# One adaLN block on 8 cores: normalisations split between two engines, stages and clock fillers reordered

**Trace summary.** The page is one execution under the profiler, slowest core; times in us unless marked ns, Lnnn a source line. Parts: engine busy times, 40 slices in busy tenths (PEclk is TensorE's granted clock), DMA queues, the critical chain, the costliest instruction groups (busy, mean ns, idle before and its releaser), DMA issues.

```text
span 131.6 us, 4364 instructions; the slowest of 8 cores (127.4 to 131.6 us)
## 1 busy us (share of the span) xinstructions
PE 114.5 (87%) x1591; PEld 75.4 (57%) x1591; DVE 90.8 (69%) x203; ACT 68.8 (52%) x130; POOL 32.1 (24%) x61
## 2 busy tenths in 40 slices
PE   0695689999998999999969699999999779799970
PEld 0254247889896686464534335554868344389970
DVE  5566999368996789596517464643498999887672
ACT  3711580896559995852565257427341762356600
POOL 5655600000000091000059970000000308200060
PEclk9999999999999999995999999999999999999998
DMA  1999999988766200000074000000000000000027
GB/s 27 161 274 310 303 296 316 390 300 301 145 118 107 46 18 5 0 5 3 17 188 132 11 2 5 5 5 5 0 2 0 0 0 0 0 0 5 0 83 235
DMA packets 10900, 12.57 MB, mean 96 GB/s; under 512 B 1968, under 2 KB 7808, under 8 KB 10880
## 3 DMA queue, kind: packets, MB, share of 16 engines
q1 hardware_dynamic: 10880, 12.30, 32.8%
HBM read 5.79 MB, written 1.05 MB: 52 GB/s over the span
## 4 chain that ended last, share of the span: by engine, by line
PE 69%; DVE 8%; issue 6%; DMA 6%; ACT 5%; SPq 2%; POOL 1%; DVEq 1%; ACTq 0%; POOLq 0%
PE ps L844 13%; PE ps L1090 8%; PE ps L1025 8%; DMA w_gt<-in_L_attn_Wgt 6%; PE ps L1101 6%; PE ps L933 4%; PE ps L1060 4%; PE ps L1010 4%; PE ps L1050 4%; PE ps L1080 3%; DVE x_buf L1207 3%; ACT k_buf L786 2%; PE ps L896 2%; PE ps L1075 2%; PE ps L993 2%
## 5 line engine op out<-in xcount | busy, mean ns | idle before, releaser
L1368 DVE TENSOR_TENSOR x_buf<-ps,x_buf 128x512 f32<-128x512 f32 x16 | 11.1, 691 | 14.0 <-PE ps L1025 11.6
L756 ACT ACTIVATE x_buf<-ps,kv_scale_log 128x512 f32<-128x512 f32 x16 | 11.0, 685 | 11.5 <-PE ps L1010 11.5
L830 PE MATMUL ps<-chunk_keep 128*128 128x512 bf16 x35 | 9.7, 428 | 4.5 <-DVE chunk_keep L1169 4.5
L1025 PE MATMUL ps<-q_masked,k_buf 64*64 64x256 f32 x128 | 11.9, 425 | 1.2 <-issue 1.2
L419 POOL TENSOR_TENSOR q_masked<-k_buf 128x512 f32<-128x512 f32 x2 | 2.8, 1408 | 29.2 <-ACT k_buf L786 29.2
L607 POOL COPY chunk_decay<-h_buf 128x224 f32<-128x224 f32 x4 | 2.2, 589 | 29.2 <-ACT h_buf L739 29.2
L830 PEld LDWEIGHTS ps<-chunk_keep 128*128 128x128 bf16 x35 | 3.7, 107 | 9.4 <-issue 7.0
L852 PE MATMUL ps<-ident,x_buf 128*128 128x128 f32 x32 | 5.3, 283 | 4.1 <-DVE x_buf L1207 4.1
L1129 PE MATMUL ps<-q_masked,w_fk 128*128 128x512 f32 x16 | 7.3, 601 | 0.9 <-DVE q_masked L1411 0.9
L1256 DVE TENSOR_SCALAR arg_rhs<-mask_rhs,head_bias 128x512 bf16<-128x512 bf16 x16 | 6.3, 412 | 2.1 <-POOL head_bias L553 2.1
L1060 PE MATMUL ps<-x_buf,v_pairs 64*32 64x64 f32 x512 | 7.6, 228 | 0.0
(11 more groups left out here) (191 smaller groups left out, 292.4 us busy)
## 6 DMA issues: line engine op xcount, KB each, us to landing
q_masked<-state SPq DMA_DIRECT2D x1, 2048.0 KB, 11.7
q_masked<-state SPq DMA_DIRECT2D x2, 1024.0 KB, 10.6
wmod_or_x<-in_L_wmod SPq DMA_DIRECT2D x4, 256.0 KB, 6.6
q_masked<-late SPq DMA_DIRECT2D x16, 64.0 KB, 2.6
wmod_or_x<-in_L_attn_x SPq DMA_DIRECT2D x8, 128.0 KB, 2.5
out<-k_buf SPq DMA_DIRECT2D x3, 256.0 KB, 3.0
x_buf<-in_L_attn_x SPq DMA_DIRECT2D x2, 256.0 KB, 4.4
x_buf<-in_L_attn_x SPq DMA_DIRECT2D x1, 512.0 KB, 8.3
```

The lines of the kernel that those rows point to most:

```text
L756: a.activation(probs[e][:, u % 2, :], bank(e, 2), ACT.Exp, scale=1.0 / GATE_NORM, bias=kv_scale_log[e][:, t:t + 1]).then_inc(decay_ready[e ...
L830: mm(dst, chunk_keep[:, 0:P], chunk_keep[:], start=True, stop=True)
L1025: last = mm(bank(e, r)[chunk_rows(c), 0:SCORE_COLS].rearrange("p (h n) -> p h n", h=GROUP), kT[e][chunk_rows(r), half, cols], q_masked[e][ ...
L1368: v.tensor_tensor(part, scores_of(e), part, ALU.mult).then_inc(probs_ready[e], 1)
```

**Old kernel.**

| what | before |
|---|---|
| time, median of 2 runs | 133.01 us (132.67 to 133.34) |
| the profiled execution's own time | 133.1 us |
| its span, slowest core | 131.6 us |
| span of the eight cores | 127.4 to 131.6 us |
| mean granted TensorE clock of the cores | 0.942 to 0.985 |
| busy: TensorE, VectorE, ScalarE, GpSimd | 87%, 69%, 52%, 24% of the span |
| chain that ended last, TensorE's share | 69% |
| SyncE's issues of the query rows, element 0 and 1 | 30.37 to 36.87 us, 37.72 to 43.57 us |
| SyncE's first six issues of the decay rows | 43.72 to 48.20 us |

**Computes.**

```python
mod = (_silu(L0_c) @ L0_wmod).reshape(L0_c.shape[0], 6, 1, -1)
sa, ca, ga, sb, cb, gb = (mod[:, 0], mod[:, 1], mod[:, 2], mod[:, 3], mod[:, 4], mod[:, 5])
ga = (2 * (ga >= 0) - 1) * jnp.maximum(jnp.abs(ga), 0.25)
gb = (2 * (gb >= 0) - 1) * jnp.maximum(jnp.abs(gb), 0.25)
h = _layernorm(x, axis=-1) * (1 + ca) + sa
x = x + ga * _L0_attn_ref(h, ...)
h = _layernorm(x, axis=-1) * (1 + cb) + sb
x = x + gb * _L0_ffn_ref(h, ...)
...
# in _L0_attn_ref: q, k, v = rmsnorm(x @ Wq), rmsnorm(x @ Wk), rmsnorm(x @ Wv); g = x @ Wg
# gt = log_sigmoid(x @ Wgt) / 16; o = chunk_gate_retention(q, k, v, gt, 64)
# returns (silu(g) * rmsnorm(o)) @ Wo
# in _L0_ffn_ref: xr, xk mix x with the token before it (mu_r, mu_k)
# returns sigmoid(xr @ W_r) * (square(relu(xk @ W_k)) @ W_v)
```

**Change tried.** VectorE now normalises tiles 0 and 1 and ScalarE tiles 2 and 3, with a bias (minus mean times reciprocal deviation) that VectorE makes first. TensorE's transposes wait for the two engines by semaphores of their own. All five lists are put in another order; of these, the parts below are shown. The fillers around the second normalisation stand in five groups of three in place of one of five and one of ten. Two waits are added, one on the last exponents ahead of each filler group and one on GpSimd's constants in the key tokens.

```diff
         sync=[
-            ("queries", 0), (("decay_parts", 6), 1), ("queries", 1), (("query_rows", 0), 0), (("query_rows", 0), 1),
-            (("query_rows", 1), 0), (("query_rows", 1), 1), (("attention_out", 0), 0), (("attention_out", 0), 1),
+            (("decay_parts", 6), 1), (("query_rows", 0), 0), (("query_rows", 0), 1), ("queries", 0), ("queries", 1),
+            (("attention_out", 0), 0), (("query_rows", 1), 0), (("query_rows", 1), 1), (("attention_out", 0), 1),
             ("ffn_out", 0), ("ffn_out", 1)],
...
+            ("norm1", 0), ("normalize1", 0), ("modulate1", 0), (("round_weights", 0), 0), ("norm1", 1), ("normalize1",
+            1), (("round_weights", 1), 0), ("modulate1", 1), (("round_weights", 3), 0), ("decay_logits", 1), ("queries",
+            0), (("round_weights", 2), 0), ("keys", 1), ("queries", 1), ("keys", 0), (("value_copies", 0), 0),
+            (("value_copies", 1), 0), (("value_copies", 0), 1), (("value_copies", 1), 1), ("key_tails", 0),
...
+            ("silu_table", 0), ("gates", 0), ("kv_copies", 1), ("gates", 1), ("exp_table", 0), (("exponents", 0), 0),
+            ("raw_gates", 0), ("query_eps", 1), (("exponents", 0), 1), (("exponents", 1), 0), ("query_eps", 0),
+            (("exponents", 1), 1), (("exponents", 2), 0), (("exponents", 2), 1), (("exponents", 3), 0), ("gate_copies",
+            1), (("exponents", 3), 1), (("exponents", 4), 0), (("heads_out", 0), 0), (("exponents", 4), 1),
...
+            (("heads_out", 1), 0), (("heads_out", 1), 1), (("head_norm", 1), 0), (("head_norm", 1), 1), ("norm2", 0),
+            ("normalize2", 0), ("modulate2", 0), ("norm2", 1), ("normalize2", 1), (("relu", 0), 0), (("relu", 1), 0),
+            ("modulate2", 1), ("sigmoid", 0), (("split_operand", 0), 1), (("split_operand", 1), 1), (("split_operand",
+            2), 0), (("relu", 0), 1), (("relu", 1), 1), (("split_operand", 3), 0), (("split_operand", 2), 1),
+            (("split_operand", 3), 1), ("sigmoid", 1)],
         tensor=[
...
-            (("attend", 7), 1), (("attention_out", 0), 0), (("attention_out", 1), 0), (("head_norm", 1), 1),
-            (("keep_clock", 5), 0), (("attention_out", 0), 1), (("attention_out", 1), 1), ("modulate2", 0),
-            (("keep_clock", 10), 0), ("modulate2", 1), ("ffn_keys", 0), ("ffn_keys", 1), ("receptance", 0),
-            ("receptance", 1), ("ffn_out", 0), ("ffn_out", 1)],
...
+            (("cross", 7), 0), (("head_eps", 1), 0), (("attend", 7), 0), (("cross", 7), 1), (("head_eps", 1), 1),
+            (("attend", 7), 1), (("head_norm", 1), 0), (("head_norm", 1), 1), (("attention_out", 0), 0),
+            (("attention_out", 1), 0), (("attention_out", 0), 1), (("attention_out", 1), 1), (("keep_clock", 3), 0),
+            ("modulate2", 0), (("keep_clock", 3), 1), (("keep_clock", 3), 2), (("keep_clock", 3), 3), (("keep_clock",
+            3), 4), ("ffn_keys", 0), ("modulate2", 1), ("receptance", 0), ("ffn_keys", 1), ("receptance", 1),
+            ("ffn_out", 0), ("ffn_out", 1)],
...
-            (("arg_constants", 0), 0), ("norm1_stats", 0), ("logit_weights", 0), (("arg_constants", 1), 0), ("norm1",
-            0), ("first_modulation", 0), ("norm1_stats", 1), (("round_weights", 0), 0), ("norm1", 1), ("modulate1", 0),
-            (("arg_constants", 2), 0), (("round_weights", 1), 0), (("arg_constants", 3), 0), ("modulate1", 1),
...
+            ("norm1_stats", 0), ("norm1", 0), ("first_modulation", 0), (("arg_constants", 0), 0), (("arg_constants", 1),
+            0), ("logit_weights", 0), ("norm1_stats", 1), (("arg_constants", 2), 0), (("round_weights", 0), 0),
+            ("norm1", 1), ("modulate1", 0), (("round_weights", 1), 0), ("head_constants", 0), ("modulate1", 1),
+            (("arg_constants", 3), 0), (("round_weights", 3), 0), ("decay_logits", 1), (("decay_parts", 0), 1),
+            (("decay_parts", 1), 1), (("arg_constants", 4), 0), (("decay_parts", 2), 1), (("decay_parts", 3), 1),
+            (("decay_parts", 4), 1), (("arg_constants", 5), 0), (("decay_parts", 5), 1), (("round_weights", 2), 0),
+            (("arg_constants", 6), 0), (("arg_constants", 7), 0), (("decay_parts", 6), 1), (("value_copies", 0), 0),
+            (("value_copies", 1), 0), ("key_tokens", 0), ("query_sums", 1), ("query_sums", 0), (("value_copies", 0), 1),
+            ("key_tokens", 1), ("scale_logs", 0), (("value_copies", 1), 1), ("key_scale", 0), (("arg_constants", 8), 0),
+            ("query_decays", 0), (("arg_constants", 9), 0), (("arg_constants", 10), 0), (("arg_constants", 11), 0),
...
+            (("chunk_states", 1), 1), (("probs", 0), 1), (("probs", 1), 0), (("arg_constants", 13), 0),
+            (("arg_constants", 14), 0), ("raw_gates", 0), (("arg_constants", 15), 0), (("probs", 1), 1), (("probs", 2),
+            0), ("gate_signed", 0), ("query_eps", 0), (("probs", 2), 1), ("query_eps", 1), (("probs", 3), 0), (("probs",
+            3), 1), (("probs", 4), 0), (("heads_out", 0), 0), (("probs", 4), 1), (("heads_out", 0), 1), (("probs", 5),
...
+            1), 0), (("head_norm", 1), 1), (("add_input", 0), 0), (("add_input", 1), 0), (("norm2_stats", 0), 0),
+            (("norm2_stats", 1), 0), (("add_input", 0), 1), ("norm2", 0), (("add_input", 1), 1), (("norm2_stats", 0),
+            1), (("norm2_stats", 1), 1), ("token_shift", 0), (("mix", 0), 0), (("mix", 1), 0), ("norm2", 1), (("mix",
+            2), 0), (("mix", 3), 0), (("ffn_squares", 0), 0), (("ffn_squares", 1), 0), ("token_shift", 1), (("mix", 0),
...
+            def normalize(e, src, norm):
+                act.wait_ge(nbias_ready[e], norm)
+                for t in range(TILES // 2, TILES):
+                    a.activation(z[e][:, t, :], src[:, t, :], ACT.Identity, scale=rstd[e][:, t:t + 1],
+                                 bias=norm_bias[e][:, t:t + 1]).then_inc(z_ready_act[e], 1)
+
+            def normalize1(e):
+                normalize(e, x_buf[e], 1)
+
+            def normalize2(e):
+                act.wait_ge(x1_ready[e], 2)
+                normalize(e, x1[e], 2)
+
...
             def transposes(e, src, first_bank, before):
                 for t in range(TILES):
-                    pe.wait_ge(z_ready[e], before + t + 1)
+                    if t < TILES // 2:
+                        pe.wait_ge(z_ready[e], before + t + 1)
+                    else:
+                        pe.wait_ge(z_ready_act[e], before + t - TILES // 2 + 1)
                     for half in range(HALVES):
...
             def modulate2(e):
-                transposes(e, z[e], 2, TILES)
+                transposes(e, z[e], 2, TILES // 2)
 
             def keep_clock_here(_, count):
+                pe.wait_ge(decay_ready[B - 1], HALVES * TILES)
                 keep_clock(count, bank(1, 2))
...
             def normalize(e, src):
-                for t in range(TILES):
+                v.scalar_tensor_tensor(out=norm_bias[e][:], in0=ln_mv[e][:, :, 0], scalar=-1.0, in1=rstd[e][:],
+                                       op0=ALU.mult, op1=ALU.mult).then_inc(nbias_ready[e], 1)
+                for t in range(TILES // 2):
                     v.tensor_scalar(z[e][:, t, :], src[:, t, :], ln_mv[e][:, t, 0:1], rstd[e][:, t:t + 1],
                                     ALU.subtract, ALU.mult).then_inc(z_ready[e], 1)
...
+                dve.wait_ge(pool_const, const_count["all"])
```

More of the change, by code:

```diff
@@ L53, in stage_orders @@
         gpsimd=[
-            ("decay_products", 1), ("decay_products", 0), ("query_decays", 0), ("gated_outputs", 0), ("gated_outputs",
-            1), ("query_decays", 1), (("split_weights", 0), 0), (("split_weights", 2), 0), ("token_shift", 0),
-            ("token_shift", 1), (("split_weights", 1), 0), ("ffn_out", 0)],
+            ("decay_products", 1), ("decay_products", 0), ("query_decays", 1), ("gated_outputs", 0), ("query_decays",
+            0), (("split_weights", 0), 0), ("gated_outputs", 1), (("split_weights", 1), 0), (("split_weights", 2), 0),
@@ L57, in stage_orders @@
+            ("token_shift", 0), ("token_shift", 1), ("ffn_out", 0)],
         scalar=[
[L58 to L71, removed]
@@ new lines, in stage_orders @@
+            (("value_copies", 1), 0), (("value_copies", 0), 1), (("value_copies", 1), 1), ("key_tails", 0),
+            ("decay_products", 1), ("key_tokens", 0), ("scale_logs", 0), ("key_scale", 0), ("key_tails", 1),
+            ("decay_products", 0), ("key_tokens", 1), ("scale_logs", 1), ("key_scale", 1), ("kv_copies", 0),
+            ("silu_table", 0), ("gates", 0), ("kv_copies", 1), ("gates", 1), ("exp_table", 0), (("exponents", 0), 0),
+            ("raw_gates", 0), ("query_eps", 1), (("exponents", 0), 1), (("exponents", 1), 0), ("query_eps", 0),
@@ new lines, in stage_orders @@
+            (("exponents", 1), 1), (("exponents", 2), 0), (("exponents", 2), 1), (("exponents", 3), 0), ("gate_copies",
+            1), (("exponents", 3), 1), (("exponents", 4), 0), (("heads_out", 0), 0), (("exponents", 4), 1),
```

(64 more changed lines are left out.)

4 lines of the change are left out of this document (removed).

**Estimate beforehand.** TensorE was taken to bound the kernel, with 69% of the chain that ended last. Savings of 1.5 + 1.2 + 0.3 + 0.8 = 3.8 us, less about 0.4 us for query waits, gave 129.6 us, range 126.8 to 132.8.

**After the run.** Slower: a run takes 3.0% more time than it did.

The changed kernel takes 137.34 us (median of 11 runs, 135.72 to 138.44), the kernel before 133.21 us beside it: slower by a ratio of 1.0303, with a 95% interval from 1.0249 to 1.0357. The forecast was 129.6 us, so it went the other way. The profiled execution of the changed kernel took 136.08 us, with spans of 129.1 to 134.6 us on the eight cores. In some executions, the profiled one of the kernel before among them, the granted clock stands at 0.81 at the end on some of the cores, and the end takes longer there (41.1 us from the last attend on cores 4 and 5, 39.3 on the cores at the full clock); where that is so, stretches of the trace are compared and not only times.

What follows compares the result with a forecast made beforehand.

Steps and rivals of the forecast that it cites:

- charge of about 0.4 us for the late queries: Of the 3.8 us saved, about 0.4 us was expected to go to waits for the later query rows.
- the strongest way to the other side: VectorE's query decays and first scores could wait 5 us, ending at 134.5 us; slower by over 2% had chance 0.09.
- The savings: Sum over the start, the attention steps and the second normalisation: 1.5 + 1.2 + 0.3 + 0.8 = 3.8 us.
- The start: First normalisation: element 0 normalised ahead of the logit weights on two engines, modulated ahead of roundings; 1.5 of possible 3 us.
- The attention steps: Query sums placed before GpSimd's gate products save 1.2 us of TensorE idling; moving gate copies may give 0.3 us.
- The second normalisation: Split of element 1's tiles, and element 0's receptance filling element 1's mixing, counted as 0.8 us in all.

**Why the prediction was wrong.**

**The main cause of the 4.1 us loss is one wait in VectorE's list.** The change made SyncE issue six decay rows ahead of the 16 query transfers, and put VectorE's query decays (the queries times their decays), which wait for those transfers, ahead of the key scale of the other element, which does not. VectorE stood 2.37 us on the slowest core (1.9 to 3.9 us on the eight). So the key scale came late, and with it the chunk products that TensorE makes from it; TensorE stood 1.93 us ahead of them, and much of the work behind ran at the lower level of its clock. With the query decays put behind the key scale and nothing else touched, the changed kernel took 133.09 us, a ratio of 0.998 to the kernel before, so the loss needs that move. With the two moves alone put into the kernel before, it took 137.27 us, a ratio of 1.035, so together they are enough for such a loss, though VectorE's wait was longer there (5.2 to 5.6 us). That the move on SyncE is needed is not shown: with it alone undone the changed kernel still took 136.99 us, with TensorE waiting for the decay rows instead.

The Trainium skill, in "PSUM — Partial Sum Buffer", section "Engine vs sequencer instructions", says that the queues of ScalarE, VectorE and GpSimd are strictly first in, first out. The traces agree: the input of the other element's key scale was done on ScalarE at 48.80 us, and VectorE took it up at 51.11 us, behind the wait of 2.37 us.

**The step that failed** is the prediction's charge of about 0.4 us for the late queries: they cost about 4 us (137.34 us with the wait, 133.09 us without). It named them as the strongest way to the other side, with up to 5 us of waiting for the query decays and the first scores, and then gave slower a chance of 0.09. What it did not name is who pays: the other element's key scale, which stands behind the decays in VectorE's list. The profile before held the price. There six decay rows took SyncE 4.48 us and eight query transfers 5.85 to 6.50 us; behind the split, whose issue ended at 37.56 us, they end near 48 us, and with 2.6 us from issue to landing the decays can start at about 50 us (an estimate from these numbers). The key scale behind them had run at 46.84 us.

**The savings failed as well.** The prediction counted 3.8 us of them. With the loss removed the kernel is level with the kernel before (0.998, 0.992 to 1.004), so at most about 1 us reached the time.

**The clock had no term in the sum.** The moved query decays bring the second chunk products 2.9 us sooner (51.8 to 48.9 us, medians of the cores) and the first cross products 4.4 us sooner (62.5 to 58.1 us). The difference, 1.5 us, is work that stood longer at the lower level: the second modulation took 2.0 to 3.6 us on the eight cores of the changed kernel, and 1.95 to 2.3 us without the wait. The hole is not the only thing that goes ahead of such a fall. In the kernel before, without a hole at this place, cores 3 and 7 had a clock of 0.74 to 0.87 from 55 to 64 us.

**The start** was forecast to save 1.5 us. Element 0 was modulated 4 us sooner, but its next step on VectorE stood behind the normalisation of element 1, whose input landed at 13.84 us on the slowest core; TensorE waited 3.34 us there, and 2.5 to 3.5 us on the others. On four cores the clock held and the value products ended near 37.2 us, 1.9 us sooner than before; on four it fell to 0.50 to 0.72 from 17 to 22 us, and they ended at 38.8 to 40.8 us. The median gain is 1.1 us, and the metric takes the slowest core. With 14 more fillers in the hole the clock was 1.00 on all eight and the time 134.87 us, a ratio of 1.019 in place of 1.030.

**The attention steps** were forecast to save 1.5 us, most of it a hole of 1.23 us in TensorE's scores that the prediction put down to a query sum of 1.77 us on VectorE. That cause was read wrongly. The hole stood in the middle of one unit's scores, where the kernel has no wait; on another core of the same execution it was there (0.96 us) beside a sum of 0.72 us, and on a third the sum took 1.61 us without it. What opens it stays open. The sum itself did fall to 0.68 us once GpSimd was idle beside it. But a wait of 1.43 us came ahead of the head means, and from the first cross products to the last attend the median core took 31.5 us, as against 31.4.

**The second normalisation** was forecast to save 0.8 us, and saved about 0.65: from the last attend to the end of the program, the cores at the full clock took 38.6 us, as against 39.3. Element 1's tiles took 1.3 us on the two engines in place of 1.8, and one element's receptance covers the other's mixing.

**What stays open.** With the loss removed, the exponents start 2.0 us sooner than before (50.4 for 52.4 us), and the cross products no sooner (58.1 for 57.9 us). The gate products at half speed (3.5 us for 1.98) fill most of that. But with the scores put back ahead of them the gates took 1.98 us and the kernel still 132.88 us, as the clock then fell on the work behind, so the order of the gates isn't the cause by itself. Which wait holds the cross products then wasn't tried, nor were the moved query decays together with the filled start.

**What to carry to other kernels.**

An engine's list is a queue: before a stage that waits for a transfer moves ahead of another, work out when the transfer lands, by counting every issue in front of it at its measured pace (0.7 to 0.9 us from one to the next here). Undoing the late transfer only moved the wait to the next group on the same queue; moving the waiting stage behind work that was ready took the whole 4 us back. And price a hole on TensorE with the work behind it at half clock, on the slowest core and not on the median.

**What the runs showed of the hardware that was not expected.**

The clock does not fall alike on the eight cores. After the wait at the start of the changed kernel, the granted clock from 17 to 22 us was 1.00 on cores 0, 3, 4 and 5 and 0.50 to 0.72 on cores 1, 2, 6 and 7. The length of the wait alone does not sort them: in the 4 us before, core 5 was busy for 1.31 us and kept its clock, and core 1 was busy for 1.40 us and lost it. Nor does the core: with the same start, seven of the eight kept the clock in the execution with the query transfers first, and five in the one with the query decays moved. With the hole filled all sixteen cores of two executions kept it.

There is a value between the two levels. With the query transfers first, the granted clock at the end of the slowest core was 0.81 while TensorE was busy throughout, in its stretches:

```profile
110.00:122.00 12.00, 12.00 (x45) 7.72 (x44) 8.53 (x12) 6.63 (x12) 1.04 (x1) 0.86 0.00 0
122.00:132.00 10.00, 9.14 (x68) 8.83 (x66) 6.73 (x12) 2.64 (x5) 2.57 (x2) 0.81 0.16 54
```

Cores 0 to 3 of that run all show 0.81 there, and cores 4 to 7 show 1.00. The Trainium skill, in "TensorE: Matmul & The Clock Gate", section "Seeing it yourself", tells of a peak-current limit that takes a whole die to 13/16 of the clock, which is 0.81. The trace agrees in the value. In the die it agrees in this run alone, and the measurements decide: with the hole at the start filled, cores 2 to 5 show 0.81 at the end, two of each die; with the hole filled and the query transfers first, cores 0 to 3 and 6 and 7; in the kernel before, cores 4 and 5. In all four the cores come in pairs (0 and 1, 2 and 3, 4 and 5, 6 and 7). Why these executions met it, and the other six profiled ones did not, no run here shows.
